# Narrow attention on four row tiles with its loop written out, and filler products in TensorE's gaps

### Which function is being tuned?

```python
x = x + L0_xattn(layernorm(x), ctx, ...)
x = x + L0_attn(layernorm(x), ...)
x = x + L0_ffn(layernorm(x), ...)
x = x + L1_xattn(layernorm(x), ctx, ...)
x = x + L1_attn(layernorm(x), ...)
x = x + L1_ffn(layernorm(x), ...)

# inside L1_attn, b=16, s=64, NH=16 heads of HD=16
q, k, v = (heads(h @ W + bias) for W, bias in ((Wq, bq), (Wk, bk), (Wv, bv)))
scores = einsum('bhqd,bhkd->bhqk', q, k) / sqrt(HD)
scores = scores * sigmoid(h @ cg_W + cg_b + cons_vec @ am_W + am_b)[..., None]   # a gate per head and query
ctx = einsum('bhqk,bhkd->bhqd', softmax(scores), v)
ctx = ctx * 0.3 + mha(h, h, ca_...) * 0.7          # "ca": 4 heads of 64
ctx = ctx * 0.85 + mha(ctx, ctx, mc_...) * 0.15    # "mc": 4 heads of 64
return ctx @ Wo + bo
```

### Which lines change?

- A helper issues `count` bfloat16 products of 128x128 by 128x512 into a bank that nobody reads. It is called with 18 before the transposes of five norms (all but the one that is folded into the quantised feed-forward part), with 7 at the end of each cross-attention and with 7 after each of the "ca" and "mc" output projections. In the norm of the second cross-attention it first waits for the key projections made ahead.
- In the narrow attention the masked queries are 128x2x2x64 per batch in place of 128x2x8x64. The scores are taken from four row groups of 32 rows each, into one bank for each group (banks 0 to 3), so there is one set of score banks in place of two; the outputs use two banks in place of one. The sixteen batches are written out without a hardware loop, and the orders of VectorE, ScalarE and TensorE within a batch change.
- TensorE's first scores now also wait until ScalarE has moved the four query/key banks of the "ca" attention, whose first value projection goes to banks 6 and 7.
- One semaphore of the cross-attention mask is shared by both layers.

```diff
@@ -72,6 +72,13 @@
     ins = pe.matmul(out, left[0], right[0], start=start, stop=False)
     ins = pe.matmul(out, left[0], right[1], start=False, stop=False)
     return pe.matmul(out, left[1], right[0], start=False, stop=stop)
+def keep_busy(c, pe, bank, count):
+    for _ in range(count):
+        pe.matmul(c.psum[:, bank, :].rearrange("p (a n) -> p a n", n=P), c.identity_bf[:],
+                  bc(c.ones_bf[:], 1, BANK // P), start=True, stop=True)
...
@@ -213,6 +220,8 @@
     def __init__(self, c, use, stat_use, turn_bank=4):
         self.c, self.use, self.turn_bank = c, use, turn_bank
         self.split = None
+        self.idle_bank, self.idle_after = 7, []
         self.rows = RowStatistics(c, stat_use)
...
@@ -283,6 +292,10 @@
                 act.activation(feat(k), bank(k), ACT.Copy).then_inc(feat_act, 1)
         def tensor(pe):
+            if self.idle_bank is not None:
+                for sem, value in self.idle_after:
+                    pe.wait_ge(sem, value)
+                keep_busy(c, pe, self.idle_bank, 18)
             for k in range(tiles):
                 for h in range(2):
                     pe.wait_ge(xn_ready, TT * use + 2 * k + h + 1)
...
@@ -857,6 +870,7 @@
                 project_k(b + 2)
         values(steps - 1)
         turn_inverse(steps - 1)
+        keep_busy(c, pe, TURN_BANK, 7)
     def scalar(act):
         weights.wait(act)
...
@@ -1095,6 +1109,10 @@
     SCORE_BANK, UNIT_BANK, TURN_BANK, O_BANK = 0, 2, 4, 6
     POSITION_BANK = (SCORE_BANK, UNIT_BANK)
     V_BANK = SCORE_BANK if positions else UNIT_BANK
+    def v_bank(g):
+        return O_BANK if middle and isinstance(g, int) and g == 0 else V_BANK
     def sync(sp, first):
         def load(g, slot):
@@ -1200,7 +1218,7 @@
         def project_v(g, slot):
             pe.wait_ge(paired, 4 * (use + 1))
             for n in range(2):
-                bank = c.psum[:, V_BANK + n, :]
+                bank = c.psum[:, v_bank(g) + n, :]
                 if positions:
                     pe.wait_ge(dve_moved, unit_dve * (r0 + g) + n + 1)
                 else:
@@ -1315,7 +1333,7 @@
         def move_units(g, slot):
             for u in range(unit_act):
                 act.wait_ge(act_done, unit_act * (g0 + g) + u + 1)
-                bank, n = c.psum[:, (UNIT_BANK if u < 4 else V_BANK) + u % 2, :], u % 2
+                bank, n = c.psum[:, (UNIT_BANK if u < 4 else v_bank(g)) + u % 2, :], u % 2
                 if u < 4:
                     dst = (q_g, k_g)[u // 2][slot][:, n * BANK:(n + 1) * BANK]
                     act.activation(dst, bank, ACT.Identity, scale=scale,
@@ -1522,17 +1540,14 @@
-def narrow_attention(c, q_scaled, k_all, v_w, v_cols, inputs_ready, norm_use, diag_base, scratch_scope):
+def narrow_attention(c, q_scaled, k_all, v_w, v_cols, inputs_ready, banks_free, scratch_scope):
     s = Stage()
-    pairs = 8
+    pairs, rows_of = 8, 4
     xb = [c.sb(f"n_x{i}", [P, DC, 2, S], F32, scratch_scope) for i in range(2)]
-    q_diag = [c.sb(f"n_qd{i}", [P, DC, 8, S], F32, scratch_scope) for i in range(2)]
+    q_diag = [c.sb(f"n_qd{i}", [P, DC, 2, S], F32, scratch_scope) for i in range(2)]
     v2 = [c.sb(f"n_v{i}", [P, D], F32, scratch_scope) for i in range(2)]
...
@@ -1552,40 +1567,36 @@
             pool.wait_ge(sem, value)
         def diagonal(b, half):
-            for m in range(DC):
-                pool.tensor_tensor(q_diag[half][:, m, :, :], bc(q_scaled[:, m, bass.ds(S * b, S)], 1, 8),
-                                   bc(c.head_rows[:], 2, S), ALU.mult).then_inc(diag_ready, 1)
+            pool.tensor_tensor(q_diag[half][:], bc(q_scaled[:, :, S * b:S * (b + 1)], 2, 2),
+                               bc(bc(c.pair_rows[:], 1, DC), 3, S), ALU.mult).then_inc(diag_ready, 1)
         def twice(b, half):
-            pool.tensor_copy(xb[half][:], bc(c.xn_feat[:, :, bass.ds(S * b, S)], 2, 2)).then_inc(x_twice, 1)
-        def body(i, last=False):
-            for half in range(2):
-                b = 2 * i + half
-                if not (last and half == 1):
-                    pool.wait_ge(scores_done, b)
-                    diagonal(b + 1, 1 - half)
-                pool.wait_ge(v_done, b - 1)
-                twice(b, half)
+            pool.tensor_copy(xb[half][:], bc(c.xn_feat[:, :, S * b:S * (b + 1)], 2, 2)).then_inc(x_twice, 1)
+        def body(b, half):
+            if b + 2 >= B:
+                return
+            pool.wait_ge(scores_done, b + 1)
+            diagonal(b + 2, half)
+            pool.wait_ge(v_done, b + 1)
+            twice(b + 2, half)
         for b in range(2):
             diagonal(b, b)
             twice(b, b)
-        pool.wait_ge(scores_done, 1)
-        diagonal(2, 0)
-        with pool.Fori(1, B // 2 - 1) as i:
-            body(i)
-        body(B // 2 - 1, last=True)
+        for b in range(B):
+            body(b, b % 2)
     def tensor(pe, start):
         def scores(b, half):
-            pe.wait_ge(diag_ready, DC * (b + 1))
-            wait_free(pe, shifted, b - 1)
-            for i in range(pairs):
-                m, j = divmod(i, 4)
-                ins = pe.matmul(c.psum[:, half, i * S:(i + 1) * S],
-                                q_diag[half][:, m, 2 * j:2 * j + 2, :].rearrange("p j q -> p (j q)"),
-                                k_all[:, m, bass.ds(S * b, S)], start=True, stop=True)
+            pe.wait_ge(diag_ready, b + 1)
+            wait_free(pe, shifted, b)
+            for m in range(DC):
+                for i in range(rows_of):
+                    rows = slice(32 * i, 32 * i + 32)
+                    ins = pe.matmul(c.psum[:, i, m * S:(m + 1) * S],
+                                    q_diag[half][rows, m, :, :].rearrange("p j q -> p (j q)"),
+                                    k_all[rows, m, S * b:S * (b + 1)], start=True, stop=True)
             ins.then_inc(scores_done, 1)
         def project_v(b, half, before_last=lambda: None):
@@ -1613,38 +1624,32 @@
             wait_free(pe, o_moved, b)
         def values(b, half):
-            for i in range(pairs):
-                m, j = divmod(i, 4)
-                u, rows = i // 2, slice((i % 2) * S, (i % 2 + 1) * S)
-                ins = pe.matmul(c.psum[32 * j:32 * j + 32, O_BANK, m * P:(m + 1) * P],
-                                v2[half][rows, 32 * i:32 * i + 32], probs_t[rows, u * P:(u + 1) * P],
-                                start=True, stop=True)
+            for m in range(DC):
+                rows = slice(m * S, (m + 1) * S)
+                for i in range(rows_of):
+                    ins = pe.matmul(c.psum[32 * i:32 * i + 32, O_BANK + m, 0:P],
+                                    v2[half][rows, m * P + 32 * i:m * P + 32 * i + 32],
...
-                else:
-                    project_v(b, half)
+        def body(b, half):
+            if b + 1 < B:
+                scores(b + 1, 1 - half)
+            if b == 0:
+                project_v(b, half)
+            else:
+                turn(b - 1, 1 - half)
+                project_v(b, half, before_last=lambda: values_ready(b - 1))
+                values(b - 1, 1 - half)
         if start:
-            for sem, value in inputs_ready:
+            for sem, value in [*inputs_ready, *banks_free]:
                 pe.wait_ge(sem, value)
             scores(0, 0)
             return
-        body(0, first=True)
-        with pe.Fori(1, B // 2 - 1) as i:
-            body(i)
-        body(B // 2 - 1, last=True)
+        for b in range(B):
+            body(b, b % 2)
         turn(B - 1, 1)
         values_ready(B - 1)
...
-                    move_turned(b - 1)
-                move_v(b, half)
-        body(0, first=True)
-        with act.Fori(1, B // 2) as i:
-            body(i)
-        other_head(B - 2)
+        def body(b, half):
+            if b:
+                move_turned(b - 1)
+            if b + 1 < B:
+                exps(b + 1, 1 - half)
+            move_v(b, half)
+            if b:
+                other_head(b - 1)
+        exps(0, 0)
+        for b in range(B):
+            body(b, b % 2)
         move_turned(B - 1)
         other_head(B - 1)
@@ -1698,11 +1699,18 @@
             dve.wait_ge(sem, value)
         def softmax(b, half):
-            src = c.psum[:, half, :].rearrange("p (t k) -> p t k", t=pairs)
+            src = c.psum[:, 0:rows_of, 0:DC * S]
+            dst = probs[half][:].rearrange("p (i m) k -> p i m k", m=DC)
             dve.wait_ge(scores_done, b + 1)
-            dve.tensor_reduce(neg_max[:, half, :], src, AX.X, ALU.max, negate=True).then_inc(max_done, 1)
+            dve.tensor_reduce(neg_max[:, half, :].rearrange("p (i m) -> p i m", m=DC),
+                              src.rearrange("p i (m k) -> p i m k", m=DC), AX.X, ALU.max, negate=True)\
+               .then_inc(max_done, 1)
             dve.wait_ge(max_done, b + 1)
-            dve.tensor_tensor(probs[half][:], src, bc(neg_max[:, half, :], 2, S), ALU.add).then_inc(shifted, 1)
+            wait_free(dve, turned, b - 1)
```

(92 more changed lines are left out.)

### What does the profiler show before the change?

The page is one execution under the profiler, slowest core; times in us unless marked ns, Lnnn a source line. Parts: engine busy times, 40 slices in busy tenths (PEclk is TensorE's granted clock), DMA queues, the critical chain, the costliest instruction groups (busy, mean ns, idle before and its releaser), DMA issues.

```text
span 856.9 us, 19381 instructions
## 1 busy us (share of the span) xinstructions
PE 746.4 (87%) x7548; PEld 570.0 (67%) x7548; DVE 549.0 (64%) x1242; ACT 381.0 (44%) x993; POOL 289.5 (34%) x334
## 2 busy tenths in 40 slices
PE   4899998699999988997679999779999878867997
PEld 2688887567788767666547766564778643636886
DVE  5587777635544652999648888667368652347577
ACT  1467666123332321565357777503345532322453
POOL 3656575281111500210245555310545203300351
PEclk9999999899999999999899999969979987977899
DMA  4401130110002110032001116100000000000011
GB/s 156 148 28 38 40 133 6 38 46 23 23 24 62 37 51 1 25 86 86 13 26 39 38 39 188 44 1 0 1 1 0 1 1 1 20 1 1 12 44 49
DMA packets 26044, 33.66 MB, mean 39 GB/s; under 512 B 3809, under 2 KB 17265, under 8 KB 25970
## 3 DMA queue, kind: packets, MB, share of 16 engines
q1 hardware_dynamic: 25970, 32.63, 12.3%
HBM read 31.55 MB, written 1.05 MB: 38 GB/s over the span
## 4 chain that ended last, share of the span: by engine, by line
PE 59%; DVE 21%; ACT 13%; issue 5%; POOL 1%; DMA 1%; DVEq 0%; ACTq 0%; SPq 0%; POOLq 0%
ACT L1p L879 7%; PE psum L339 6%; PE psum L72 5%; PE psum L1211 5%; PE psum L73 5%; PE psum L74 5%; PE psum L1182 3%; PE psum L810 3%; PE psum L1858 3%; PE psum L800 2%; PE psum L1757 2%; PE psum L823 2%; PE psum L1237 2%; PE psum L1196 2%; PE psum L1245 1%
## 5 line engine op out<-in xcount | busy, mean ns | idle before, releaser
L879 ACT ACTIVATE L0p<-psum,L0nm 128x256 f32<-128x256 f32 x128 | 59.0, 473 | 42.2 <-DVE L0nm L913 42.2
L879 ACT ACTIVATE L1p<-psum,L1nm 128x256 f32<-128x256 f32 x128 | 58.9, 472 | 32.3 <-DVE L1nm L913 32.3
L1556 POOL TENSOR_TENSOR n_qd<-q_feat,head_rows 128x512 f32<-128x512 f32 x32 | 34.0, 1084 | 52.2 <-PE psum L1586 30.7
L913 DVE TENSOR_REDUCE L1nm<-psum 128x1 f32<-128x256 f32 (+1 forms) x96 | 42.9, 503 | 6.0 <-PE psum L800 5.9
L1377 DVE TENSOR_REDUCE a_nm<-psum 128x8 f32<-128x512 f32 x16 | 11.0, 686 | 53.3 <-PE psum L1245 53.3
L290 PE MATMUL psum<-identity,xn_tok 128*128 128x128 f32 x80 | 18.3, 423 | 29.9 <-DVE xn_tok L241 29.9
L913 DVE TENSOR_REDUCE L0nm<-psum 128x1 f32<-128x256 f32 (+1 forms) x96 | 42.9, 503 | 1.4 <-PE psum L800 1.4
L290 PEld LDWEIGHTS psum<-identity,xn_tok 128*128 128x128 f32 x80 | 16.2, 224 | 31.6 <-DVE xn_tok L241 19.6
L2438 DVE SCALAR_TENSOR_TENSOR x_tok<-psum,m_prob,x_tok 128x256 f32<-128x256 f32 x64 | 26.9, 474 | 13.4 <-PE psum L74 13.4
L1136 POOL TENSOR_TENSOR a_w_high<-ahead_ctx,ones 128x512 fp32r<-128x512 f32 x7 | 9.1, 1296 | 73.7 <-DMA ahead_ctx<-in_L_attn_pos 73.7
L1211 PEld LDWEIGHTS psum<-ahead_ctx,a_xp 128*128 128x128 f32 x256 | 29.2, 192 | 6.3 <-issue 3.2
(11 more groups left out here) (332 smaller groups left out, 2300.4 us busy)
## 6 DMA issues: line engine op xcount, KB each, us to landing
L0ctx<-in_ctx SPq DMA_DIRECT2D x16, 256.0 KB, 2.6
ahead_ctx<-in_ctx SPq DMA_DIRECT2D x16, 256.0 KB, 2.7
L1ctx<-in_ctx SPq DMA_DIRECT2D x16, 256.0 KB, 2.6
ahead_ctx<-in_L_attn_w SPq DMA_DIRECT2D x8, 385.5 KB, 2.9
f_raw<-in_w_t SPq DMA_DIRECT2D x8, 256.0 KB, 3.4
x_tok<-in_x SPq DMA_DIRECT2D x2, 512.0 KB, 4.8
a_wo<-in_L_attn_out_kernel SPq DMA_DIRECT2D x1, 1024.0 KB, 7.1
m_up_raw<-in_L_ffn_W SPq DMA_DIRECT2D x8, 128.0 KB, 2.2
```

What stands on the lines that cost most here:

```text
L879: ins = act.activation(probs[slot][:, i, :], c.psum[:, i, 0:NKV], ACT.Exp, bias=neg_max[:, slot, i:i + 1], accum_out=row_sum[:, slot, i:i ...
L913: dve.tensor_reduce(neg_max[:, n % 2, low:high], c.psum[:, low:high, 0:NKV], AX.X, ALU.max, negate=True).then_inc(max_done, 1)
L1556: pool.tensor_tensor(q_diag[half][:, m, :, :], bc(q_scaled[:, m, bass.ds(S * b, S)], 1, 8), bc(c.head_rows[:], 2, S), ALU.mult).then_inc(d ...
```

### How long did it take before?

| What | before |
|---|---|
| median of 3 runs | 859.61 us (858.6 to 861.24) |
| the profiled execution: its time, and the span of its profile | 858.78 us, 856.9 us |
| TensorE matmuls busy | 746.4 us (87% of the span) |
| VectorE, ScalarE, GpSimd busy | 549.0, 381.0, 289.5 us |
| share of the chain that ended last | PE 59%, DVE 21%, ACT 13%, issue 5% |
| mean granted TensorE clock over the span | 0.948 of full speed |
| narrow attention, first value projection after the early scores to its last value product | about 611.4 to 682.7 us |
| pitch of one batch in it, where TensorE has no gaps (scores at 657.64 and 661.56) | 3.92 us |
| TensorE's idle time before the transposes of the norms at 11.80, 169.53, 423.13, 570.83 and 782.08 us | 11.80, 4.52, 4.58, 4.52, 4.52 us |
| TensorE's idle time before the output projections at 156.40 and 556.23 us | 1.92, 2.24 us |
| TensorE's idle time after the "ca" and the "mc" output projection | 1.50, 1.60 us |

### What did the forecast say?

TensorE was taken as the bound, by its work and by a clock that falls after gaps. Fillers at 10 us plus the narrow attention at 7 us gave 17 us, so 842 us, 831 to 854 for eight times in ten.

### Faster or slower?

The edit saved 3.0% of the run time.

The changed kernel takes 833.83 us (median, 832.08 to 836.58) against 860.27 us for the kernel before on the same chip: ratio 0.9697, 95% interval 0.9665 to 0.9730. It is faster by about 26 us. The profiled execution has a span of 830.3 us against 856.9 us, 26.6 us less.

The account below looks back on a forecast made before the run.

Parts of the forecast that it names:

- The fillers: Unread products in the gaps at norms and cross-attention output projections: about 12 us returned, counted as 10.
- The smaller places: First cross-attention's output projection 1.4 us, second norm 1, fourth norm 2, last norm 2.
- the overruns: Some unread products would outlast their gap and delay work, so about 12 us was counted as 10.
- The fillers behind the two wide output projections: After the two wide output projections: they precede work already at full clock and return nothing.
- The narrow attention: Sixteen batches, 3.92 to about 3.6 us each, save 5 us; half-clock work gives 4; discounted total 7 us.
- the later start: In the narrow attention, the first scores start 1 us later.
- the risk: In the narrow attention, TensorE busy only some 74% of each batch might stay at low clock; saving discounted to 7 us.
- The stretch at half clock: In the narrow attention, 8.4 us at half clock for little more than one batch would give back 4 us.
- The strongest way to the slower side: Narrow attention's clock stays low, batches about 5.2 us; with overrunning fillers about 865 us; slower in all 0.07.

### Why was the prediction right in direction and range, and small in one term?

**The main cause.** The kernel is 26 us faster for two reasons of about equal size that add up. Filler products, whose results nobody reads, keep TensorE at its full clock over the gaps at norms and at the cross-attentions' output projections, so the products behind them take their full-clock time: the granted clock over the second output projection is 1.00 with fillers and 0.71 without, and with the fillers alone the kernel took 847.2 us against 859.3. And score products of 32 rows, four side by side, take 0.67 us a batch in place of 1.90, which lifts TensorE off the pace of the narrow attention: with the new narrow attention alone the kernel took 843.9 us, and with all of the change except that the scores contract over 128 rows again, it took 844.4 us in place of 833.8. A smaller share of the second gain comes from GpSimd's smaller query build.

**The forecast of 842 us, with 831 to 854 us, held the time of 833.8 us**, near its low end. Step by step:

- *The fillers, put at about 12 us and counted as 10.* Right as a sum: added alone they gave 12.1 us, and without them the changed kernel took 10.0 us more (843.9 us). The output projection of the second cross-attention went from 10.07 to 7.15 us (2.9 forecast, 2.9 found) and the gate projection from 9.03 to 7.13 us (2.0 forecast, 1.9 found). The trace of the changed kernel has 13.8 us less outside the narrow attention; in the kernel with fillers alone it is 12.7 us. Of the 13.8 us, 1.4 us lies between the second norm and the fourth, where a product group at the first self-attention's end ran at full clock (6.28 us against 7.96 before); only two of the six kernels with fillers showed that, three others took 7.97 us and the last 7.76, so it is luck and not to be counted on; without it the trace has 12.4 us.
- *The smaller places.* Here single terms missed and made up for one another. The first cross-attention's output projection gave 1.5 us (1.4 forecast). The second norm was put at 1 us and gave less than 0.1, as its shorter transposes ran into a wait for GpSimd. The stage behind the fourth norm gave 1.0 us (2 forecast), the last norm and what follows 3.1 us (2 forecast). No sign of the overruns for which 2 us were taken off showed in the trace: only the first filler delayed its norm by much (transposes at 14.04 us in place of 11.80), and it cost nothing, as the products behind waited for GpSimd anyway (first context products at 24.13 us before, 24.06 after).
- *The fillers behind the two wide output projections return nothing.* Right: without them the kernel took 833.5 us.
- *The narrow attention, put at 5 us for the batches, 4 for the half-clock stretch, 1 back for the later start, and cut to 7 for the risk.* This is the term that was mis-sized: the stage gave 12.8 us. The later start cost 1.1 us, as forecast. The scores take 0.67 us, estimated at 0.6, and VectorE sets the pace, as forecast. But a batch takes 3.40 us and not 3.6, and the batches outside the half-clock stretch gave 8.9 us with the stage's ends.
- *The stretch at half clock would give back 4 us.* It gave about 5, but not by going: the clock was at 0.50 for 10.2 us in the changed kernel and for as long before (the 8.4 us of the forecast was the length of a window inside the stretch). The two batches there went from 14.05 to 9.02 us because TensorE has less work in each: the one that ran almost wholly at half clock took 6.92 us, and such a batch now takes 4.62. The other (7.13 us before) had also held a wait of 1.7 us for VectorE. So the size was near by luck.
- *GpSimd was left out of the sum.* The smaller query build is part of the gain in the new order. With short scores but queries built eight heads wide, a batch took 3.63 us, the narrow stage 3.6 us more (with a second stretch at half clock in it), and the kernel 838.8 us in place of 833.8. VectorE sets the pace once TensorE is light, and its multiply of two on-chip operands took 1.39 us where it started behind GpSimd's builds and 0.69 us where it started ahead of them. In the kernel before, with builds as wide, its mean over eleven batches was 0.69 us. The Trainium skill, page "SBUF — State Buffer", section "Who interferes with whom", says that VectorE and GpSimd share one pair of ports to on-chip memory (SBUF) under an exclusive lock, and that a VectorE instruction with two SBUF inputs contends with a GpSimd instruction that reads SBUF. The trace agrees: of two VectorE operations of the same size, only the one with two SBUF inputs grew (851 to 1041 ns on average), and the one that reads its large operand from PSUM stayed at 692 ns.
- *The strongest way to the slower side, a clock that stays low for all batches, about 865 us.* It did not happen. TensorE was busy for 27.69 of 34.00 us in the full-clock part at a granted clock of 1.00, 81% where some 74% was forecast. A weaker form of the risk was real: one low stretch in the changed kernel and two with the wide queries. The price was also added up too low: 20 us more in the narrow attention and 10 us less by the fillers make about 870 us, and not 865.
- *The loop written out* had no term, and rightly: with the old attention and the loop written out, a batch stayed at 3.93 us. A stage 3.3 us shorter in that run came with a low stretch of 3.4 us in place of 10.2; whether the edit causes that stays open.

The row tiling itself behaves as the Trainium skill has it on its page "TensorE: Matmul & The Clock Gate", section "Why this matters for your kernels": products with few contraction rows, put into different row groups, run at the same time, by its figure 3.07 times as fast for four tiles of 32 rows and 512 columns. Here, with 64 columns, eight products went from 1.90 to 0.67 us, 2.8 times.

### What carries over to other kernels?

Look for products that take 1.2 to 1.4 times their usual time behind a gap in which TensorE waits for a norm or an eviction: unread products that fill that gap, and end before the wait does, return the difference; a gap behind which the products already run at full clock returns nothing. Put them ahead of the slow product and not behind it: the output projections of the "ca" and "mc" attentions still take 9.74 and 8.76 us in the changed kernel, against 7.13 us at full clock, as the waits of 4.77 us ahead of them are not filled. What filling them returns was not measured. Where several heads are masked into one product of full height, give each row group its own product and bank: that shortens TensorE's work and the masking work beside it at once. When an engine is lifted off the pace, price the next one with what runs beside it, here VectorE with GpSimd, and not from its quiet rows alone; look also at which of the two starts first.

### What did the hardware show that was not expected?

- Work at half clock in the narrow attention was repriced, not removed. A batch in the low stretch cost 6.9 us before and 4.6 us after; at full clock 3.92 and 3.40 us. The low stretch cost the TensorE-heavy batch more, 3.0 against 1.2 us.
- The low stretch in the narrow attention is of uneven length though the code ahead of it is alike: 10.2 us before, changed and with fillers alone; 6.8 us in the changed kernel without any filler, and also without those behind the two wide output projections; 3.4 us with the old attention's loop written out; and none in the new attention with long scores. Each time it began behind the pauses of the first batches (3.89 us busy out of 5.50 in the changed kernel).
- The multiply of VectorE took 0.69 us when it started 0.08 us ahead of GpSimd's builds, and 1.39 us when it started 0.19 us behind them. In the changed kernel GpSimd's build took 1.09 us where the multiply had started first, and 0.61 us where the build had; the multiply took 0.69 and 0.95 us.
- At the start of the program 18 fillers took 6.67 us, and 4.05 us everywhere else, though the profile's clock column reads 1.00 there. The clock of a program's first products is better read from their durations.
